# Per-tile maximum, lookup banks and degree count of the attention hops restated in a four-layer graph network

## The edit

In each hop the maximum over four tiles, one strided `tensor_reduce` of 128x2048 f32, becomes two instructions: a `tensor_tensor` maximum of the first two tiles with the last two, into `pairs`, which lies over the `picked` buffer, and a `scalar_tensor_tensor` that takes the maximum of the two halves. The order of these with the readers and writers of `picked` is kept by new waits. The type pick from the lookup banks, one `tensor_tensor` over four adjoining PSUM banks, becomes four, one for each bank, and PE writes the lookups of 96 columns side by side in place of at a distance of 128. In the second hop DVE adds each step's count into `degree` (four small additions a batch); `count_degrees`, which did that with PE and ACT after the hop, is gone, with four small DVE instructions and two buffers of its preparation.

```diff
@@ hop_edges @@
+    pairs = picked.rearrange("p t m c -> p (t m c)")[:, 0:SB * 2 * P].rearrange("p (s h c) -> p s h c", s=SB, h=2)
...
-                        ins = pe.matmul(lookups[s][:, t * P:t * P + 3 * NREL], hot_t[:, b % 2, s, t * P:(t + 1) * P],
+                        ins = pe.matmul(lookups[s][:, t * 3 * NREL:(t + 1) * 3 * NREL], hot_t[:, b % 2, s, t * P:(t + 1) * P],
...
+        if hop == 1:
+            dve.memset(S.degree[:, :], 0.0)
...
             if stage == 0:
                 dve.wait_ge(spread.sem, spread.at(b))
-                dve.wait_ge(laned.sem, laned.at(b))
+                dve.wait_ge(paired.sem, paired.at(b))
...
                 if b:
-                    dve.wait_ge(raws.sem, raws.at(b - 1))
+                    dve.wait_ge(laned.sem, laned.at(b - 1))
...
-                dve.tensor_tensor(picked[:, :, 0:3, :], S.four_banks.rearrange("p (k m c) -> p k m c", m=P // NREL, c=NREL)[:, :, 0:3, :],
-                                  typed[:, b % 2].rearrange("p s t c -> p (s t) c").unsqueeze(2).to_broadcast([P, SB * TG, 3, NREL]), ALU.mult).then_inc(picks.sem, 1)
+                for s in range(SB):
+                    ins = dve.tensor_tensor(picked[:, s * TG:(s + 1) * TG, 0:3, :], lookups[s][:, 0:TG * 3 * NREL].rearrange("p (t m c) -> p t m c", t=TG, m=3),
+                                            typed[:, b % 2, s].unsqueeze(2).to_broadcast([P, TG, 3, NREL]), ALU.mult)
+                ins.then_inc(picks.sem, 1)
...
+            elif stage == 4 and hop == 1:
+                at_j = blocks(dve, b)
+                dve.wait_ge(own_counted.sem, own_counted.at(b * SB + SB - 1))
+                for s in range(SB):
+                    i = b * SB + s
+                    if i:
+                        dve.wait_ge(counts.sem, counts.at(i - 1))
+                    col = S.degree[:, bass.ds(at_j[s], 1)]
+                    dve.tensor_tensor(col, col, S.step_count[:, i:i + 1], ALU.add).then_inc(counts.sem, 1)
...
             elif stage == 6:
                 dve.wait_ge(reached.sem, reached.at(b))
+                dve.wait_ge(raws.sem, raws.at(b))
+                dve.tensor_tensor(pairs[:, :, :, :], reach[:, b % 3, :, 0:2, :], reach[:, b % 3, :, 2:4, :], ALU.max).then_inc(paired.sem, 1)
+                dve.wait_ge(paired.sem, paired.at(b))
                 if b >= 2:
                     dve.wait_ge(lane_turned.sem, lane_turned.at(b - 2))
-                dve.tensor_reduce(lane[:, b % 2], reach[:, b % 3].rearrange("p s t c -> p s c t"), axis=AXX, op=ALU.max).then_inc(laned.sem, 1)
+                dve.scalar_tensor_tensor(lane[:, b % 2], pairs[:, :, 0, :], -FAR / 2, pairs[:, :, 1, :], ALU.max, ALU.max).then_inc(laned.sem, 1)
@@ attention_hop @@
-    if hop == 1:
-        count_degrees(k, cst, psum, S)
@@ layer_attention, on_dve @@
-        V(dve.tensor_tensor(walk.step[:, :], walk.step[:, :], walk.count[:, :], ALU.subtract))
-        V(dve.tensor_scalar(walk.step[:, :], walk.step[:, :], 1.0, float(NB - 1), ALU.add, ALU.min))
-        for half in range(2):
-            dve.tensor_scalar(S.step_hot[:, half, :], cst.iota[:, 0:NB], walk.step[:, half:half + 1], None, ALU.is_equal)
@@ build @@
-        banks = ctx.enter_context(nc.psum_tensor("banks", [P, 8 * 512], F32))
-        psum = [banks[:, i * 512:(i + 1) * 512] for i in range(8)]
-        S.four_banks = banks[:, 0:4 * 512]
+        psum = [ctx.enter_context(nc.psum_tensor(f"bank{i}", [P, 512], F32)) for i in range(8)]
```

More of the change, by code:

```diff
@@ L449, in walk_schedule @@
     j_row = scratch("j_row" + tag, [1, blocks * P], F32)
-    w.count, w.step = count, step
     w.table = sb("table" + tag, [1, 2, blocks * P], I32)
@@ L529, in schedule @@
     walk.close()
-    return walk
+    return walk.table
 def build_adjacency(k, sb, cst, psum, A, S):
@@ L1091, in hop_edges @@
     looked, typed_made, picks, raws, scored, reached = [k.sig(n) for n in ("own_looked", "type_hot", "type_picked", "raw_made", "step_scored", "step_reached")]
-    laned, lane_turned = k.sig("lane_made"), k.sig("lane_turned")
+    paired, laned, lane_turned = k.sig("lanes_paired"), k.sig("lane_made"), k.sig("lane_turned")
     most_made, rise_made, largest, spread, faded = k.sig("step_most"), k.sig("rise_made"), k.sig("largest_made"), k.sig("largest_spread"), k.sig("fade_made")
     gaps, weighed, summed, added = k.sig("sum_gap"), k.sig("sum_weights"), k.sig("block_summed"), k.sig("block_added")
-    own_counted = k.sig("own_counted")
+    own_counted, counts = k.sig("own_counted"), k.sig("degree_added")
     landed = lambda g: tails[g % TURNS].at(sum(tiles[g % TURNS:g + 1:TURNS]) - 1)
@@ L1308, in hop_edges @@
         e.wait_ge(rows_in.sem, rows_in.at(BSTEPS - 1))
-    for s in (hot_made, own_made, looked, typed_made, picks, raws, scored, reached, laned, lane_turned, most_made, rise_made, largest, spread, faded, gaps,
+    for s in (hot_made, own_made, looked, typed_made, picks, raws, scored, reached, paired, laned, lane_turned, most_made, rise_made, largest, spread, faded, gaps,
               weighed, summed) + ((step_cols,) if hop == 0 else ()):
         s.close(batches)
-    for s in (added, rows_in) + ((own_counted,) if hop == 1 else ()):
+    for s in (added, rows_in) + ((own_counted, counts) if hop == 1 else ()):
         s.close(BSTEPS)
@@ L1355, in attention_hop @@
         restore_rows(k, arena, dram, start, square_at.at())
[L1358 to L1383, removed]
 def restore_rows(k, arena, dram, least, end):
@@ L1400, in layer_attention @@
     sorted_edges(k, cst, keep, carver(arena, region), S)
-    walk = schedule(k, keep, keep, cst, psum, S.first_a, TG, BSTEPS, "_b")
-    S.walk = walk.table
+    S.walk = schedule(k, keep, keep, cst, psum, S.first_a, TG, BSTEPS, "_b")
     S.slots = keep("walk_slots", [1, S.walk.shape[2]], I32)
@@ L1419, in layer_attention @@
     cst.block_lane = keep("block_lane", [P, NB], F32)
-    S.step_hot, S.count_t = keep("step_hot", [P, 2, NB], F32), keep("step_count_turned", [P, 2, P], F32)
     src_t = first("source_rows", [P, 7, P], F16)
```

## The computation

```python
def _agg(entity_emb, relation_emb, W, head, tail, edge_type):
    n = entity_emb.shape[0]
    a_input = jnp.concatenate([entity_emb[head], entity_emb[tail]], axis=-1)
    e = jnp.sum(a_input @ W * relation_emb[edge_type], axis=-1)
    e = jax.nn.leaky_relu(e, LEAKY_SLOPE)
    m = jax.ops.segment_max(e, head, num_segments=n)
    ex = jnp.exp(e - m[head])
    denom = jax.ops.segment_sum(ex, head, num_segments=n)
    alpha = ex / denom[head]
    agg_emb = jax.ops.segment_sum(entity_emb[tail] * alpha[:, None], head, num_segments=n)
    return agg_emb + entity_emb
...
deg = jax.ops.segment_sum(jnp.ones((src.shape[0],), x.dtype), src, num_segments=n)   # used in the fourth layer
```

## Where the time went without the edit

| What | Value |
| --- | --- |
| time, median of 3 runs | 4503.85 us (4502.9 to 4506.43) |
| time of the profiled execution | 4503.85 us |
| its span | 4502.2 us |
| PE busy | 3040.5 us (68%) |
| DVE busy | 3392.0 us (75%) |
| ACT busy | 2104.7 us (47%) |
| POOL busy | 1731.0 us (38%) |
| the two hops, first to last start of the POOL issues at L1121 | 1158.9 to 3267.2 us |

### One profiled run, no edit

How to read it: one execution, slowest core, us unless ns; L and a number is a source line. 1 busy time by engine, 2 the same in 40 slices (tenths; PEclk the granted TensorE clock), 3 DMA queues, 4 the chain that set the end, 5 groups by cost and what they waited for, 6 DMA issues and landing times. The chain is left out here.

```text
span 4502.2 us, 61902 instructions
## 1 busy us (share of the span) xinstructions
PE 3040.5 (68%) x16266; PEld 2267.0 (50%) x16267; DVE 3392.0 (75%) x7111; ACT 2104.7 (47%) x5569; POOL 1731.0 (38%) x1694
## 2 busy tenths in 40 slices
PE   5888888887255555555435555555546888779878
PEld 2444444466255555555435555555535888435434
DVE  8888888842588888888668888888858885444345
ACT  4555555551344444444345555555527885132231
POOL 0000000062577777777277777777700000021010
PEclk7999999988555555555555555555555555889988
DMA  0000000030322222222122222222230000000000
GB/s 21 0 0 0 0 0 0 0 161 1 69 67 67 67 67 67 67 67 69 31 71 66 69 67 67 67 67 67 63 162 1 1 1 2 11 4 1 4 9 8
DMA packets 136540, 183.42 MB, mean 41 GB/s; under 512 B 48763, under 2 KB 110116, under 8 KB 135396
## 3 DMA queue, kind: packets, MB, share of 16 engines
q0 software_dynamic: 50048, 77.77, 7.6%
q1 hardware_dynamic: 85348, 84.60, 6.9%
q10 hardware_dynamic: 896, 18.10, 0.9%
HBM read 158.02 MB, written 22.33 MB: 40 GB/s over the span
## 5 line engine op out<-in xcount | busy, mean ns | idle before, releaser
L1121 POOL DMA_INDIRECT adjacency<-dram_table,sorted_dst x1564 | 1555.9, 995 | 672.7 <-issue 425.8
L1148 PE MATMUL banks<-adjacency 128*128 x3520 | 779.5, 419 | 463.6 <-ACT adjacency L1180 463.6
L1148 PEld LDWEIGHTS banks<-adjacency 128*128 128x128 f32 x3520 | 759.3, 332 | 507.2 <-issue 507.2
L1193 ACT ACTIVATE adjacency<-adjacency 128x128 f32<-128x128 bf16 x1760 | 537.9, 397 | 50.2 <-DVE adjacency L1241 50.0
L1286 DVE TENSOR_REDUCE adjacency<-adjacency 128x512 f32<-128x2048 f32 x110 | 399.5, 3632 | 125.7 <-ACT adjacency L1193 125.7
L1180 ACT ACTIVATE adjacency<-adjacency 128x2048 f32<-128x2048 f32 x110 | 210.3, 1912 | 565.2 <-DVE adjacency L1218 565.2
L1921 PE MATMUL banks<-adjacency,cheb_parts 128*128 128x512 f16 (+1 forms) x2100 | 437.0, 367 | 52.5 <-ACTq L97 31.7
L665 ACT ACTIVATE adjacency<-banks 128x400 f32 x590 | 296.9, 503 | 318.6 <-PE banks L637 313.5
L1173 PE MATMUL banks<-ident,adjacency 128*128 128x128 f32 x440 | 122.6, 434 | 447.5 <-DVE adjacency L1286 447.5
L2190 POOL TENSOR_TENSOR cheb_y<-cheb_y,cheb_gain 128x512 f32<-128x512 f32 (+1 forms) x21 | 24.1, 1150 | 984.2 <-DVE cheb_y L2106 984.2
L634 PE MATMUL banks<-cell_hot,src_hot 128*128 128x400 f16 x1180 | 319.7, 353 | 74.0 <-DVE cell_hot L572 73.0
(11 more groups left out here) (497 smaller groups left out, 6100.8 us busy)
## 6 DMA issues: line engine op xcount, KB each, us to landing
adjacency<-dram_src_rows SPq DMA_DIRECT2D x440, 128.0 KB
adjacency<-dram_table,sorted_dst POOLq DMA_INDIRECT x1564, 2.5
dram_adjacency<-adjacency ACTq DMA_DIRECT2D x1, 17600.0 KB, 46.3
adjacency<-dram_adjacency SPq DMA_DIRECT2D x1, 15387.5 KB, 39.4
dram_table<-adjacency SPq DMA_DIRECT2D x8, 291.0 KB, 6.1
adjacency<-dram_adjacency SPq DMA_DIRECT2D x1, 2212.5 KB, 14.5
dram_nodes<-x_nodes SPq DMA_DIRECT2D x1, 800.0 KB, 4.3
x_nodes<-dram_nodes SPq DMA_DIRECT2D x1, 800.0 KB, 5.8
```

The costliest lines, as they stand in the source:

```text
L1121: pool.indirect_dma_start(ring[:, j % (RG * TG), :], None, dram["table"], bass.IndirectOffsetOnAxis(ap=S.dst_i[:, j:j + 1], axis=0)).then_ ...
L1148: ins = pe.matmul(sums[b % 2][:, s * W1:(s + 1) * W1], reach[:, b % 3, s, t, :], ring[:, bass.ds(at_r[s], TG), :][:, t, 0:W1], start=(t == ...
L1193: ins = act.activation(reach[:, b % 3, s, t, :], hot[:, b % 2, s, :, t], ACT.Identity, scale=-FAR, bias=score[:, b % 2, s * TG + t:s * TG ...
```

## Forecast, written ahead of the run

POOL's back-to-back DMA issues and DVE's nearly equal batches were taken to bound the hops together. From 4504 us, minus 8 for drain and preparation, plus 55 for contention, gave 4551 us, between 4492 and 4615; slower by over 0.2% had chance 0.65.

## On the chip

New time over old: 1.0088, so slower.

With the change the kernel took 4540.22 us (median of 4 runs, 4537.75 to 4545.33) against 4503.46 us, so it is 36.8 us slower. The ratio of the two kernels is 1.0088 (95% interval 1.0076 to 1.01); more runs went into it than into these medians, and the 22 recorded runs of the changed kernel lie between 4537.75 and 4548.63 us.

A forecast was written before the change was run, and what follows sets the result against it.

The forecast's parts named there:

- two SBUF operands of f32 hold an issue: Both new maxima, 1.8 us together, read two SBUF operands; an issue falling into the 1.2 us one waits 0 to 1.2 us.
- the next issue still meets the one-hot of the other side behind the maxima: After an issue held in the 1.2 us maximum, the next still meets L1292, beside which issues take 1.67 us, usually 0.94.
- The case that f32 operands hold nothing up: Alternative in which the new maxima, reading two SBUF operands, delay no POOL issue: 4496 us.
- nothing saved on DVE reaches the end: DVE gains about 1.6 us a batch, but those 176 us turn into its waiting for POOL.
- the degree additions fit into DVE's 1.0 us idle: The degree additions were to fit into DVE's 1.0 us idle before the reduce.
- two engines bound the hops together: POOL's back-to-back tail DMA issues take 1013 us a hop, 18.4 us a batch; DVE's own batch is 18.3 us.
- The drain and the removed preparation: Drain after a hop's last issue, 2 to 4 us a hop, plus about 1 us of removed preparation: 8 us saved.
- the contention: POOL issues lengthened beside DVE's two-SBUF-operand maxima: 0.5 us more a batch, 55 us on POOL's path.
- the case that the prediction gave as the way to the other side: Issues fall between the locks, L1292's 0.7 us is lost less often, hops shrink 0.2 us a batch more: 4474 us.
- The 1.46 us that the prediction read beside the tail multiplication: Length of a POOL issue beginning during L1230, which reads two SBUF operands; 0.94 us is usual.

## Review

### Why the prediction was right on the direction, and where its terms were off

The prediction was 4551 us (4492 to 4615), slower; 4540.2 us was measured.

**The main cause** of the 36.8 us is the new 1024-element maximum. It reads two SBUF operands, and an indirect DMA issue of GpSimd that starts inside it ends only 0.82 us after it: 81 of the 1564 issues, 44.8 us in all. GpSimd issues without a pause in both hops (no gap between issues over 0.4 us), so its stream is as long as its issues with the 0.30 us between them: 42.0 us more, of which 7.6 us came back in the drains (34.7 us of span in the profiled execution). The maximum alone cost 40 us (ratio 1.0085, POOL's issues 1556 to 1610.5 us busy), while a reduce with one operand and the same length (1.24 against 1.23 us) in its place, which leaves out half of the maximum, held up no issue and gained 28 us (0.9935). Nor did any of the 106 issues that started inside the `tensor_tensor` with one SBUF and one PSUM operand take over 0.95 us. So the second SBUF operand, and not the operation or the shorter batch, is what holds an issue.

**The step that two SBUF operands of f32 hold an issue, and that the next issue still meets the one-hot of the other side behind the maxima,** held: issues of up to 1.95 us beside the maximum, and 63.5 us lost beside that one-hot where it was 61.3. The case that f32 operands hold nothing up did not come.

**The step that nothing saved on DVE reaches the end** (176 us forecast as lost in waiting) held. DVE waited 216.9 us for POOL's reports in place of 52.9, 164 us more. With a quarter of the tail loads left out the change was worth 139 us (4467.5 to 4328.0, one run each), which is what DVE saved: 1.49 us a batch in the first hop and 1.04 in the second, for a forecast of 1.6.

**The step that the degree additions fit into DVE's 1.0 us idle** missed. With their gaps they take 1.61 us, and with the reduce kept the second hop's batch grew by 0.42 us beyond the 0.20 of the split pick (forecast 0.2). That kernel, all of the change but the new maxima, cost 38 us (1.0082). So the change without its new maximum would have been as slow. In the whole change the longer DVE chain does not show, because DVE waits for POOL anyhow. The two parts lose 40 and 38 us alone and 37 together (ratios 1.0085, 1.0082 and 1.0088, which their intervals do not tell apart), so they do not add. In both the time is lost in POOL's issues, which grew by 54.6 and by 36.3 us; what differs is DVE, which waits 274.0 us for POOL with the maximum alone and 50.7 us with the rest alone. That in the first POOL sets the batch and in the second DVE does, and that only the slower of the two counts, is argued from these waits and not shown by a run.

**The reading that two engines bound the hops together** held. POOL's 1013 us a hop was right (1014.0 and 1016.0 measured), and DVE was level with it: in 49 of 54 batch intervals DVE's chain of 18.3 us ran with no wait for POOL, and POOL fell short only in the other five, by about 1.7 us. With a quarter of the issues gone and nothing else changed the kernel gained only 40.5 us. The prediction did not draw the consequence: that a longer DVE chain, too, would cost time at the end.

**The drain and the removed preparation,** forecast at 8 us, measured 3.6 + 4.0 us, with 0.3 us lost at the start.

**The term that was mis-sized** is the contention: 0.5 us a batch, 55 us, against 42.0 us or 0.38 us a batch. The single price was near: 0.55 us for each issue that met the maximum. But only 81 met it in 110 batches. In 27 batches an issue began within 0.03 us of the maximum's start and was not held, and the next began just before the second maximum (0.69 us) and was not held either; this is in part the case that the prediction gave as the way to the other side, and where the issues fall was luck. The second maximum held none at all: the issue released by the first has about 0.82 us left, and the next starts 0.30 us later, when the second is over. And the issues beside the tail multiplication lost 2.2 us in place of 12.0: when DVE waits for POOL's report it starts the multiplication mostly 0.1 to 0.3 us after an issue has begun, and is done (0.9 us) before the next, where it had mostly started 0.3 us before one. The 1.46 us that the prediction read beside the tail multiplication was a rare case: 93 issues lost 12.0 us there, 0.13 us each.

The Trainium skill ("SBUF — State Buffer", "Who interferes with whom") says that a DVE instruction with two SBUF inputs contends with a GpSimd instruction that reads SBUF, and that `tensor_reduce` never contends on trn2. The traces agree on both: an issue that began some 0.3 us into the `tensor_tensor` took 1.76 us, and one that began as far into the one-operand `tensor_reduce` took 0.95 us, where 0.94 is usual.

### What to carry to other kernels

Where GpSimd issues DMAs without a pause and the rest waits for them, cost a VectorE rewrite by what it does to the issues, not by its own duration: a `tensor_reduce` of 3.63 us replaced by two-operand instructions of 1.23 and 0.69 us gained 1.7 us a batch on VectorE and lost 40 us, 0.36 us a batch, at the end. Before counting on idle time of one engine, see whether another is level with it: here 0.5 us a batch more on GpSimd's issues cost about 40 us, and so did a VectorE batch that was 0.2 us longer in one hop and 0.6 us in the other. A part of a change that costs nothing in the whole may be hidden by another part's loss, so take the parts singly.

### What the runs showed of the hardware that had not been expected

The strided reduce does not grow in step with its elements: four values for each of 512 outputs took 3.63 us, two for each took 1.24 us, against 1.23 us for a `tensor_tensor` of 1024 elements.

Which of the two is delayed hangs on 0.1 us. An issue that began 0.09 us or more into the 1024-element maximum was held (the longest took 1.95 us); where an issue began 0.01 us after the maximum's start it took 0.94 us, and the maximum took 1.27 us in place of 1.22.

POOL's stream fell into step with DVE's. With the reduce kept and the pick and additions added, DVE's batch grew from 18.31 to 18.93 us in the second hop, and POOL still issued 14 DMAs a batch, its extra time in that hop growing from 40.8 to 67.4 us. Unhindered, 14 issues take 14 x 1.249 = 17.5 us; the batch leaves 0.8 us over before and 1.4 us after, and the extra time is 0.8 and 1.3 us for each of 51 full batches. A held issue ends about 0.82 us after the DVE instruction that held it, and so meets the same instructions in the next batch; that this is the reason was argued from the timeline and not tried.
